# Attention output laid out by VectorE's 32x32 block transposes instead of TensorE's, in units of eight heads

## What was changed

The way from attention to the projection no longer passes TensorE. A unit of attention is now eight heads (ATTEND and XATTEND have two parts), arranged so that heads 2j and 2j+1 of a unit lie in the same 32 partitions. DVE transposes each 32x32 block of the bank (`turn`), takes the reciprocals into the attention bank and multiplies for both units at once (`norm`), and transposes the blocks back (`turn_back`). This is already the layout with features on partitions. ACT copies the hi part from there, and POOL subtracts for the lo part. HEADS_OUT, XHEADS_OUT and the PE entries OUT_T and XOUT_T are gone.

The value biases are no longer added for each sequence: since the softmax's shares sum to one, their product with Wo is added to the output bias once, at the start:

```diff
+                for n, (of, through) in enumerate((("v", "o"), ("xv", "xo"))):
+                    for k in range(NB):
+                        for part, wt in enumerate((w_hi, w_lo)):
+                            mm = pe.matmul(two[:, n, :], bcol[of][:, k:k + 1].to_broadcast([P, P]),
+                                           wt[through][:, k, :].bitcast(F32), start=(k == 0 and part == 0),
+                                           stop=(k == NB - 1 and part == 1))
+                mm.then_inc(sem("b_carried"), 1)
+                pe.wait_ge(sem("b_folded"), 2)
```

`probs` has sixteen heads and serves both attentions; `xprobs` is gone. The transposes of the maxima read 128 columns (maxima and a part of the identity beside them) instead of 32. GpSimd adds the output biases in entries of their own (X_BIAS, RES_BIAS). All five lists are new:

```diff
     "SP": (
-        ("LOAD_X", 1, 0), ("MAX_STACK", 0, 0), ("XK_STACK", -1, 0), ("LOAD_CTX", 0, 0),
-        ("XQ_STACK", -1, 0), ("K_STACK", 1, 0), ("Q_STACK", 1, 0), ("XMAX_STACK", -1, 0),
-        ("STORE", -2, 0), ("XK_SAVE", 0, 0),
+        ("LOAD_CTX", 0, 0), ("XK_STACK", -1, 0), ("MAX_STACK", 0, 0), ("XQ_STACK", -1, 0),
+        ("K_STACK", 1, 0), ("Q_STACK", 1, 0), ("XMAX_STACK", -1, 0), ("STORE", -2, 0),
+        ("XK_SAVE", 0, 0), ("LOAD_X", 2, 0),
...
+    "PE": (
+        ("LN2_T", -1, 0), ("XATTEND", -2, 1), ("SCORE", 0, 0), ("SCORE", 0, 1), ("XQ", -1, 0),
+        ("SCORE", 0, 2), ("SCORE", 0, 3), ("LN1_T", 1, 0), ("SCORE", 0, 4), ("SCORE", 0, 5),
+        ("XOUT_PROJ", -2, 0), ("SCORE", 0, 6), ("SCORE", 0, 7), ("K", 1, 0), ("SCORE", 0, 8),
+        ("XMAX", -1, 0), ("XMAX", -1, 1), ("XMAX", -1, 2), ("SCORE", 0, 9), ("SCORE", 0, 10),
+        ("Q", 1, 0), ("XMAX", -1, 3), ("XMAX", -1, 4), ("SCORE", 0, 11), ("CTX_T", 0, 0),
+        ("SCORE", 0, 12), ("ATTEND", 0, 0), ("SCORE", 0, 13), ("XMAX", -1, 5), ("SCORE", 0, 14),
+        ("XMAX", -1, 6), ("SCORE", 0, 15), ("XMAX", -1, 7), ("LN3_T", -2, 0), ("ATTEND", 0, 1),
+        ("XMAX_T", -1, 0), ("FFN", -2, 0), ("MAX", 1, 0), ("MAX", 1, 1), ("MAX", 1, 2),
+        ("XK", 0, 0), ("XSCORE", -1, 0), ("XSCORE", -1, 1), ("MAX", 1, 3), ("MAX", 1, 4),
+        ("XSCORE", -1, 2), ("MAX", 1, 5), ("XSCORE", -1, 3), ("MAX", 1, 6), ("XSCORE", -1, 4),
+        ("MAX", 1, 7), ("OUT_PROJ", 0, 0), ("MAX", 1, 8), ("MAX", 1, 9), ("XSCORE", -1, 5),
+        ("XV", 0, 0), ("XATTEND", -1, 0), ("XSCORE", -1, 6), ("MAX", 1, 10), ("MAX", 1, 11),
+        ("V", 1, 0), ("MAX_T", 1, 0), ("XSCORE", -1, 7),
+    "ACT": (
+        ("SCORE", 0, 7), ("SCORE", 0, 8), ("K", 1, 0), ("SCORE", 0, 9), ("SCORE", 0, 10),
+        ("Q", 1, 0), ("CTX_T", 0, 0), ("SCORE", 0, 11), ("SCORE", 0, 12), ("SCORE", 0, 13),
+        ("SCORE", 0, 14), ("SCORE", 0, 15), ("LN3_T", -2, 0), ("XMAX_T", -1, 0), ("FFN", -2, 0),
+        ("OUT_T", 0, 0), ("XK", 0, 0), ("XSCORE", -1, 0), ("XSCORE", -1, 1), ("XSCORE", -1, 2),
+        ("XSCORE", -1, 3), ("XSCORE", -1, 4), ("XV", 0, 0), ("XSCORE", -1, 5), ("XSCORE", -1, 6),
+        ("MAX_T", 1, 0), ("V", 1, 0), ("XSCORE", -1, 7), ("LN2_T", 0, 0), ("SCORE", 1, 0),
+        ("SCORE", 1, 1), ("XQ", 0, 0), ("XOUT_T", -1, 0), ("SCORE", 1, 2), ("SCORE", 1, 3),
+        ("SCORE", 1, 4), ("LN1_T", 2, 0), ("SCORE", 1, 5), ("SCORE", 1, 6),
+    "DVE": (
+        ("MAX", 0, 8), ("LN2", -1, 0), ("MAX", 0, 9), ("MAX", 0, 10), ("MAX", 0, 11),
+        ("XATTEND", -2, 0), ("LN1", 1, 0), ("LN2_T", -1, 0), ("XATTEND", -2, 1), ("XATTEND", -2, 2),
+        ("XATTEND", -2, 3), ("XQ", -1, 0), ("LN1_T", 1, 0), ("XOUT_PROJ", -2, 0), ("LN3", -2, 0),
+        ("XMAX", -1, 0), ("XMAX", -1, 1), ("K", 1, 0), ("XMAX", -1, 2), ("XMAX", -1, 3),
+        ("Q", 1, 0), ("XMAX", -1, 4), ("CTX_T", 0, 0), ("ATTEND", 0, 0), ("XMAX", -1, 5),
+        ("XMAX", -1, 6), ("XMAX", -1, 7), ("LN3_T", -2, 0), ("ATTEND", 0, 1), ("ATTEND", 0, 2),
+        ("FFN", -2, 0), ("ATTEND", 0, 3), ("MAX", 1, 0), ("MAX", 1, 1), ("MAX", 1, 2),
+        ("MAX", 1, 3), ("MAX", 1, 4), ("XK", 0, 0), ("MAX", 1, 5), ("MAX", 1, 6), ("MAX", 1, 7),
+        ("OUT_PROJ", 0, 0),
     "POOL": (
-        ("FFN", -2, 0), ("LN2", 0, 0), ("LN1", 2, 0), ("LN3", -1, 0),
+        ("RES_BIAS", -2, 0), ("LN3", -2, 0), ("FFN", -2, 0), ("OUT_T", 0, 0), ("LN2", 0, 0),
+        ("X_BIAS", 1, 0), ("LN1", 2, 0), ("XOUT_T", -1, 0),
```

More of the change, by code:

```diff
@@ L73 @@
[L73 to L84, removed]
@@ L129 @@
 }
[L130 to L133, removed]
+for _k in ("LN1_T", "Q", "K", "V", "OUT_PROJ", "LN2_T", "XQ", "XOUT_PROJ", "LN3_T", "FFN",
+           "CTX_T", "XK", "XV", "MAX_T", "XMAX_T"):
     FILLS[_k] = ("misc", 1)
+GIVEN_BACK = {
+    "MAX": ("max_taken", 12), "XMAX": ("xmax_taken", 8),
+    "SCORE": ("probs_ready", 16), "XSCORE": ("xprobs_ready", 8),
+    "ATTEND": ("heads_taken", 2), "XATTEND": ("xheads_taken", 2),
+    "LN1_T": ("LN1_T_lo", 1), "LN2_T": ("LN2_T_lo", 1), "LN3_T": ("LN3_T_lo", 1),
+    "Q": ("Q_lo", 1), "K": ("K_lo", 1), "V": ("v_taken", 1), "XQ": ("XQ_lo", 1),
+    "OUT_PROJ": ("res1_done", 1), "XOUT_PROJ": ("res2_done", 1),
+    "FFN": ("ffn_taken", 1), "XV": ("xv_taken", 1),
+    "CTX_T": ("CTX_T_lo", 1), "XK": ("XK_lo", 1),
+    "MAX_T": ("max_t_taken", 1), "XMAX_T": ("xmax_t_taken", 1),
+}
 FIRST_STEP, LOOP_FROM, LOOP_TO, END_STEP = -2, 6, 62, NSEQ + 2
@@ L262, in wait_pair @@
                     alone(eng)
[L266 to L273, removed]
-            "OUT_PROJ": ("res1_done", 1), "XOUT_PROJ": ("res2_done", 1),
-            "MAX_T": ("max_t_taken", 1), "XMAX_T": ("xmax_t_taken", 1),
-            "FFN": ("ffn_taken", 1), "XV": ("xv_taken", 1),
-            "CTX_T": ("CTX_T_lo", 1), "XK": ("XK_lo", 1),
-        }
         def bank_of(kind, i, c, part=0):
@@ L300, in comes_first @@
             if name == "POOL":
-                return b == 0
+                return kind == "LN1" and b == 0
             return kind in ("LN1", "LN1_T", "K", "Q")
@@ L675, in heads_out @@
[L675 to L685 removed]
+                bk = take_bank(pe, "XATTEND", i, b, u)
@@ L687, in _ @@
+                wait(pe, "xprobs_ready", 8, i, b, 4 * u + 4)
+                for odd in range(2):
+                    at = odd * T
+                    for j in range(4):
+                        h = 8 * u + 2 * j + odd
+                        mm = pe.matmul(bk[32 * j:32 * j + 32, at:at + T], xv_aug[b % 2][:, h * VW:h * VW + 32],
+                                       probs[0:C, h, 0:T], start=True, stop=True, skip_group_check=True)
+                mm.then_inc(sem("xattended"), 1)
             self_of = lambda h, k: self_t[:, h, k, :]
@@ L927, in other_weights @@
                     weight_rest(len(FIRST) + n, nm, banks["misc"][(n + 1) % 2])
+                dve.wait_ge(sem("b_carried"), 1)
+                for n, through in enumerate(("o", "xo")):
+                    dve.tensor_tensor(bo[through][:, :], blocks(banks["misc"][len(REST) % 2])[:, n, :],
+                                      bo[through][:, :], ALU.add).then_inc(sem("b_folded"), 1)
             def lo(kind):
@@ L1056, in _ @@
                 "LN3": moments("LN3", res, lambda i, b: wait(dve, "res2_done", 1, i, b, 1)),
-                "HEADS_OUT": norm_heads("HEADS_OUT", "heads_normed",
-                                        lambda i, b: wait(dve, "out_ready", 1, i, b - 1)),
-                "XHEADS_OUT": norm_heads("XHEADS_OUT", "xheads_normed",
-                                         cross_free),
+                "ATTEND": heads("ATTEND", "attended", "heads_taken", "OUT_T",
+                                after_cross("made"), after_cross("lo")),
+                "XATTEND": heads("XATTEND", "xattended", "xheads_taken", "XOUT_T",
+                                 after_self("made"), after_self("lo")),
                 "OUT_PROJ": residual1, "XOUT_PROJ": residual2, "FFN": ffn_bias,
```

262 lines of the change are left out of this document (122 added, 140 removed).

## The program it belongs to

```python
x = x + self_attention(layernorm(x))            # 16 heads of 16, causal, ALiBi: -slope_h * |i - j|
x = x + cross_attention(layernorm(x), ctx)      # 16 heads of 16, keys and values of ctx
x = x + tanh(layernorm(x) @ W @ A1 @ A2 + bias)
# attention: q, k, v = projections plus biases; softmax(q k / 4 + ALiBi) v; then @ Wo.T + bo
```

## The kernel as it stood

| | |
|---|---|
| median of 3 runs (lowest, highest) | 2367.63 us (2366.34, 2368.31) |
| span of the profiled execution | 2364.1 us; no other time of it is recorded, so the span is set beside the median |
| TensorE busy | 2213.3 us (94%) |
| VectorE busy | 1708.1 us (72%) |
| ScalarE busy | 1416.2 us (60%) |
| GpSimd busy | 718.4 us (30%) |

### Profiler output for the unedited kernel

How to read it: one execution, slowest core, us unless ns; L and a number is a source line. 1 busy time by engine, 2 the same in 40 slices (tenths; PEclk the granted TensorE clock), 3 DMA queues, 4 the chain that set the end, 5 groups by cost and what they waited for, 6 DMA issues and landing times.

```text
span 2364.1 us, 67040 instructions
## 1 busy us (share of the span) xinstructions
PE 2213.3 (94%) x22072; PEld 1844.7 (78%) x22072; DVE 1708.1 (72%) x3710; ACT 1416.2 (60%) x3066; POOL 718.4 (30%) x1372
## 2 busy tenths in 40 slices
PE   4799999999999999999999999999999999999985
PEld 3678878887887888887887888788788788788774
DVE  4477778777777777777877877777777777777762
ACT  2466666666666666666666666666666666666651
POOL 3132332333333233233233233333323323323321
PEclk9899999999999999999999999999999999999995
DMA  6534433433443443443443443343344344344320
GB/s 129 130 89 109 113 100 101 116 101 104 107 110 98 110 114 92 114 111 89 106 120 96 107 107 101 99 118 105 102 109 107 94 110 119 87 114 111 96 76 23
DMA packets 165322, 244.83 MB, mean 104 GB/s; under 512 B 20128, under 2 KB 88464, under 8 KB 162200
## 3 DMA queue, kind: packets, MB, share of 16 engines
q1 hardware_dynamic: 163612, 244.21, 39.4%
q10 hardware_dynamic: 1664, 0.01, 0.0%
HBM read 53.13 MB, written 33.56 MB: 37 GB/s over the span
## 4 chain that ended last, share of the span: by engine, by line
PE 71%; DVE 11%; POOL 7%; issue 5%; ACT 2%; SPq 2%; DMA 1%; POOLq 1%; DVEq 0%; ACTq 0%
PE ps_misc L539 14%; PE ps_misc L553 12%; PE ps_score L628 6%; PE ps_max L610 5%; PE ps_attend L652 4%; PE ps_misc L523 4%; PE ps_misc L682 4%; PE ps_score L627 4%; PE ps_score L637 4%; DVE neg_max_s L973 4%; POOL chain_n L1125 3%; PE ps_max L598 3%; PE ps_misc L697 3%; DVE st_LN L991 2%; PE ps_misc L564 2%
## 5 line engine op out<-in xcount | busy, mean ns | idle before, releaser
L811 ACT ACTIVATE probs<-ps_score 128x384 f32<-128x384 f32 x1024 | 476.3, 495 | 148.8 <-PE ps_score L628 147.8
L973 DVE TENSOR_REDUCE neg_max_s<-ps_max 128x2 f32<-128x512 f32 (+1 forms) x768 | 478.9, 678 | 5.2 <-PE ps_max L592 4.0
L818 ACT ACTIVATE xprobs<-ps_score 120x512 f32<-120x512 f32 x512 | 292.5, 597 | 250.9 <-PE ps_score L637 212.8
L1111 POOL TENSOR_SCALAR ve_LN<-mv_LN 128x2 f32<-128x2 f32 x192 | 37.0, 193 | 1105.5 <-DVE mv_LN L995 1083.2
L981 DVE TENSOR_REDUCE neg_max_x<-ps_max 128x4 f32<-128x480 f32 x512 | 316.5, 650 | 21.8 <-PE ps_max L610 10.0
L628 PE MATMUL ps_score<-q_stack,k_stack 128*128 128x256 f32 x1024 | 316.6, 335 | 0.0
L627 PE MATMUL ps_score<-q_stack,k_stack 128*128 128x128 f32 x1024 | 287.3, 281 | 6.5 <-DMA q_stack<-neg_max_t_s 3.3
L627 PEld LDWEIGHTS ps_score<-q_stack,k_stack 128*128 128x128 f32 x1024 | 195.2, 191 | 40.8 <-issue 18.6
L1139 POOL TENSOR_TENSOR res<-res,chain_n 128x512 f32<-128x512 f32 x64 | 81.5, 1274 | 410.5 <-ACT chain_n L856 410.5
L637 PE MATMUL ps_score<-xq_stack,xk_stack 128*120 128x256 f32 x1024 | 201.9, 309 | 3.9 <-DMA xq_stack<-neg_max_t_x 2.9
L598 PE MATMUL ps_max<-k_stack,q_stack 127*128 127x256 bf16 x1024 | 194.9, 281 | 4.4 <-DVE neg_max_s L973 0.8
(11 more groups left out here) (147 smaller groups left out, 5391.0 us busy)
## 6 DMA issues: line engine op xcount, KB each, us to landing
k_stack<-k_nat SPq DMA_DIRECT2D x192, 256.0 KB, 3.8
q_stack<-q_nat SPq DMA_DIRECT2D x192, 256.0 KB, 3.7
xq_stack<-q_nat SPq DMA_DIRECT2D x192, 256.0 KB, 3.7
xk_stack<-scr_xk SPq DMA_DIRECT2D x192, 128.0 KB, 2.6
x_in<-in_x SPq DMA_DIRECT2D x64, 256.0 KB, 2.7
scr_xk<-k_nat SPq DMA_DIRECT2D x32, 512.0 KB, 3.0
out_y<-res SPq DMA_DIRECT2D x64, 256.0 KB, 2.2
ctx_in<-in_ctx SPq DMA_DIRECT2D x32, 240.0 KB, 3.0
```

The costliest lines, as they stand in the source:

```text
L811: act.activation(probs[:, h % 8, :], bank_of("SCORE", i, b, h)[:, P:4 * P], ACT.Exp)\
L818: act.activation(xprobs[0:C, at:at + 2, :], blocks(bank_of("XSCORE", i, b, u))[0:C], ACT.Exp).then_inc(sem("xprobs_ready"), 1)
L973: dve.tensor_reduce(o, ins, AX.X, ALU.max, negate=True).then_inc(sem("max_taken"), 1)
```

## Forecast, written ahead of the run

TensorE was taken as nearly full, with VectorE also full in one half step. 63 steps at -1.13 us (-71), head and tail +1, took the span from 2364.1 to 2294; median 2297 us, own range 2250 to 2340, overall 2215 to 2385.

## Timing with the edit

Change in run time: -3.6%.

The changed kernel takes **2282.86 us** (median of 4, 2280.78 to 2284.04) against 2367.19 (2366.34 to 2368.31) for the kernel before: ratio 0.9641, 95% interval 0.9629 to 0.9652. The forecast was 2297, its own range 2250 to 2340. The sign and most of the mechanism held, one wait of the forecast did not exist; the sum came out 14 us too high because its terms for the steps and the tail were too high by more than its term for the head was too low.

The account below looks back on a forecast made before the run.

Parts of the forecast that it names:

- TensorE's work, -2.9 a step: Steady loop: six transpose blocks removed and attention groups joined take a net 2.9 us of 35.1 off TensorE.
- The gaps that grow by 1.8: Steady loop: TensorE's gaps grow from 2.3 to 4.1 us a step, eating 1.8 of the 2.9 saved.
- XATTEND 0 must wait for ScalarE's copy of it: First part of a step, behind XV: cross-attention waits for ScalarE's copy of the projected values, 0.6 us lost.
- The second part, 21.85 and 22.25: From the transpose of the maxima to FFN's end: 21.85 us, or 22.25 with the context's transposes.
- The 1.4 us around XOUT_PROJ: Second part of a step: 1.4 us lost ahead of XOUT_PROJ, behind VectorE's turns, ScalarE's copy and GpSimd's subtraction.
- VectorE: right in size: Per step: 4.4 us removed, 5.6 added, net +1.2 to about 27.7; block transpose 0.68, multiply 0.69, reciprocal 0.27.
- The rival of a transpose in two passes: VectorE's block transposes cost 1.25 us each, the step grows by 2.3 to 36.3, total 2440 us; chance 0.12.
- The rival "nothing gained": VectorE's first half of the step is the bound: steps of 34.9 to 35.2 us, total 2365; chance 0.10.
- The rival without gaps (2190): TensorE's pieces slide under the waits, gaps do not grow: mean step 32.3 us, total 2190; chance 0.23.
- The clock: TensorE's granted clock could fall in places at some 90% busy, making the kernel slower than before; chance 0.02.
- The head, +3: Before the first scores: folding the biases adds 16 matmul pieces and two 256-column adds, +3 us.
- The tail, -2: End of the kernel: the two serial last sequences save about 2 us.

Follow-up runs that it names:

- run 2: Changed kernel plus 12 idle TensorE transposes per sequence, placed behind XOUT_PROJ's wait for GpSimd's subtraction: 2359.3 us.
- run 6: Changed kernel with LN1_T's four transposes made three times, eight more idle TensorE transposes per sequence right ahead of score 4: 2280.25 us.
- run 1: Changed kernel plus 12 idle TensorE transposes per sequence, placed ahead of XOUT_PROJ's wait for GpSimd's subtraction: 2337.09 us.
- run 3: Changed kernel with VectorE turning cross-attention's output back twice, one more block transpose per sequence: 2325.54 us.
- run 7: Changed kernel with the low part of the cross output subtracted on VectorE instead of GpSimd: 2275.45 us.
- run 8: Changed kernel with the last two maxima and the values' projection V moved ahead of XATTEND 0 on TensorE: 2305.56 us.
- run 4: Changed kernel with VectorE turning self-attention's output back twice, one more block transpose per sequence: 2330.8 us.
- Run 5: Changed kernel with GpSimd's three memsets of the second stacks held in the head until VectorE has scaled the biases: 2272.46 us.

## Looking back

### Why the prediction came out near, and where it missed

- **TensorE's work, -2.9 a step: right.** 2.7 by busy time. Runs 2 and 6 bound what a microsecond of it is worth: whole behind the waits, nothing ahead of score 4. What the new order of the five lists is worth by itself, without the block transposes, was not tried.
- **The gaps that grow by 1.8: too large by about 0.6.** The step that failed is "XATTEND 0 must wait for ScalarE's copy of it", 0.6 lost. The order has ("XV", 0, 0) and then ("XATTEND", -1, 0): the second is one sequence behind and needs the values copied a step earlier. I took the neighbour in the list for the producer. The trace has it start 0.21 us behind the last matmul of XV, and the first part is 11.1 where 11.7 was said. Without this term the sum gives 63 x (34.0 - 0.6) = 2104 us of steps, against 2119.5 measured: near, with 0.24 a step left over, most of it 0.2 in the part with the context's transposes and 0.2 in the part with the context's keys, each in every second step.
- **The second part, 21.85 and 22.25: right** (21.8 and 22.45). The 1.4 us around XOUT_PROJ is there, by pitch 1.17 for ScalarE and 0.27 for GpSimd; the cause named, ScalarE's copy behind XQ with the exponentials behind it, is the one that runs 1, 3, 6 and 7 see. The prediction didn't see LN2_T wait for the values' copy (0.60); by the times this is free, but run 8, meant to show it, did not take it away.
- **VectorE: right in size.** Transposes 0.71 for 0.68, multiplies 0.69 as said. The reciprocal of 32 is 0.36 and not 0.27: it has twice the elements, reads SBUF and writes PSUM, where the old one of 16 read PSUM and wrote SBUF (249 ns); two make 0.2 a step, and which of these costs the 0.09 was not tried.
- **The rival of a transpose in two passes** fell with the first row. Runs 3 and 4 support its price all the same: each 0.7 us more at one of the two turns back costs 0.63 to 0.76 of a step. The two turns out of PSUM were not tried; if they cost as much, four at 1.25 would add some 4 x 0.54 = 2.2 us, an estimate, to a step that gained 1.5, and the kernel would have been slower.
- **The rival "nothing gained"** had its ground in VectorE's short part, and that is a bound indeed: 11.97 of 12.59 us busy, and run 4 passes each 0.7 us through. But the part didn't grow: without the wait of XATTEND the prediction's own pass gives 11.1 and 11.6 for it, and the trace has 11.1 and 11.8.
- **The rival without gaps (2190)** fell too. The idle time doubled, to 2.4 a step; its ground was that pieces slide under the waits, but the 0.6 by which the gaps are smaller than forecast is the wait that never was, and no such sliding.
- **The clock** stayed at 1.00 in the loop, with TensorE 93% busy.
- **The head, +3: mis-sized, measured +16.4.** The fold was priced at 16 pieces of at most 0.24 at full clock, behind which everything else went on. It is 6.65 us (58.46 to 65.11): the pieces ran at 0.43 apart, and 0.21 once the clock rose (granted 0.71 in the stretch from 58 to 66 us), and its result crosses to VectorE and back. The rest I had not looked for: VectorE gets past the scaling at 37.78 us, against 28.74 before, and the first piece of the fold starts at 58.46, where the first maxima stood at 49.31. Of these 9, 2.5 are a later landing of the biases (28.5 to 31.7 us in the profiles, with no pattern that I could tie to an edit) and 6.5 the memsets that came ahead of it. Run 5, where the landing was early too, moves the first copy of the maxima by 7.1.
- **The tail, -2: measured -7**; that the last sequences wait serially on TensorE's six blocks was in the prediction, but counted for too little. Which of the removed pieces gave the 5 was not separated.

The total was 14 us too high: the head 13 too low, the steps 23 and the tail 5 too high.

### What to carry to other kernels

When an order written as a list of (piece, offset) is played through, resolve the producer of each wait by offset before pricing it; the neighbour in the list may belong to another sequence. A piece that is removed from a queue's head takes its wait with it, and everything behind it starts earlier: look at what that will run beside. Before work is added or removed at a place, ask the trace which wait stands there: 1.23 us of TensorE cost 1.16, 0.83 and (0.86 us of it) nothing, within three microseconds of the same stretch.
